# Ten weight folds computed as three products of rounded parts, and a reordered passage between two stages

### What is the reference?

```python
def _L1_cond_ref(x, A, B, adapter_ids):
    Bx = jnp.einsum('bni,bri->bnr', x, B[adapter_ids])
    return jnp.einsum('bnr,bor->bno', Bx, A[adapter_ids])

def _L1_ffn_ref(hidden_states, gate_w, bias, Wg, Wu, Wd, Sg, Su, Sd):
    x = hidden_states.reshape(-1, 512)
    scores = jax.nn.sigmoid(x @ gate_w.T) + bias
    topk_w, topk_idx = jax.lax.top_k(scores, 4)              # 4 of 16 experts
    topk_w = topk_w / (jnp.sum(topk_w, axis=-1, keepdims=True) + 1e-20)
    cw = jnp.sum(jax.nn.one_hot(topk_idx, 16, dtype=x.dtype) * topk_w[..., None], axis=1)
    g = jnp.einsum('th,eih->eti', x, Wg)                     # folded: (Bx) @ (A.T Wg.T)
    u = jnp.einsum('th,eih->eti', x, Wu)
    zw = jax.nn.silu(g) * u * cw.T[:, :, None]
    out = jnp.einsum('eti,ehi->th', zw, Wd)
    out = out + jax.nn.silu(x @ Sg.T) * (x @ Su.T) @ Sd.T    # shared expert
    return out.reshape(hidden_states.shape)

x = x + _L0_ffn_ref(_L0_cond_ref(x, L0_cond_weights, itok_B_0_15), ...)   # router of 2 of 8, low rank
x = x + _L1_ffn_ref(_L1_cond_ref(x, L1_cond_A, L1_cond_B, itok_B_3_7), ...)
```

### What was edited?

Folds 1 to 10 become three products of rounded (f32r) parts. ScalarE rounds the fold's weights to a high part, VectorE subtracts it in place to get the low part, both a step or more ahead of the fold. `aa_sb` is split once, in step 3. The adding of the bias to `xt` moves from the middle of a VectorE step to its end, one tile ahead. The early splits of the down weights move to steps 9, 12, 15 and 18. Behind the loop the ranks stand ahead of the turns, the fold pieces are dealt out anew and go to two banks in turn, and the first tile's row load, whose row is always 0, is sent without waiting for the table.

```diff
-FOLD_AT = {1: 0, 4: 1, 7: 2, 10: 3, 13: 4, 16: 5, 19: 6, 22: 7, 25: 8, 28: 9, 30: 10}
+FOLD_AT = {1: 0, 5: 1, 8: 2, 11: 3, 14: 4, 17: 5, 20: 6, 23: 7, 26: 8, 28: 9, 30: 10}
+HIGH_AT = {3: 1, 4: 2, 7: 3, 10: 4, 13: 5, 16: 6, 19: 7, 22: 8, 25: 9, 27: 10}
+LOW_AT = {4: 1, 5: 2, 8: 3, 11: 4, 14: 5, 17: 6, 20: 7, 23: 8, 26: 9, 28: 10}
...
-SPLIT_AT = {10: 0, 14: 1, 18: 2, 22: 3}
+SPLIT_AT = {9: 0, 12: 1, 15: 2, 18: 3}
...
+        def fold_bank(k):
+            return Y if k in LAST_FOLDS[1:4:2] else F
+        def evicted(k):
+            return k - 1 if k in LAST_FOLDS[2:5] else 0 if k == LAST_FOLDS[1] else k
...
# sync
-            sp.wait_ge(s["tables"], 1)
-            sp.wait_ge(s["spare_out"], 16 * SPARE)
...
+                if isinstance(u, int) and t == 0:
+                    sp.dma_start(row_t[:, 0, :], q_rows[0:P, :]).then_inc(row_in[0], 16)
+                    sp.wait_ge(s["tables"], 1)
+                    sp.wait_ge(s["spare_out"], 16 * SPARE)
+                    return
...
# scalar
+            def fold_high(k):
+                if k >= 3:
+                    act.wait_ge(s["m_mm"], k - 1)
+                act.wait_ge(st_in[k % 3], 16 * (k // 3) + 16)
+                act.copy(fold_hi[k % 2][:, :, :], stage[k % 3][:, :, :]).then_inc(s["st_hi"], 1)
...
+                if step == 3:
+                    act.wait_ge(s["aa_in"], 32)
+                    act.copy(aa_hi[:, :, :], aa_sb[:, :, :]).then_inc(s["aa_hi"], 1)
+                if step in HIGH_AT:
+                    fold_high(HIGH_AT[step])
                 if step in FOLD_AT:
                     folded(FOLD_AT[step])
...
# tensor
+            def split_fold(k):
+                pe.wait_ge(s["st_lo"], k)
+                pe.wait_ge(s["aa_lo"], 1)
+                pe.wait_ge(s["m_ready"], k)
+                for c in range(KC):
+                    last = mm_split(F[:, :], (aa_hi[:, c, :], aa_lo[:, c, :]),
+                                    (fold_hi[k % 2][:, c, :], fold_lo[k % 3][:, c, :]), c == 0, c == KC - 1)
+                last.then_inc(s["m_mm"], 1)
...
+                if step == NT - 1:
+                    rank(step - 4)
                 base(step)
-                if step >= 4:
+                if 4 <= step < NT - 1:
                     rank(step - 4)
...
-                    fold(FOLD_AT[step])
+                        fold(0)
+                    else:
+                        split_fold(FOLD_AT[step])
...
             rank(NT - 4)
             fold(f[0], [0])
+            scores(NT - 3)
             shared_gate_up(NT - 3)
-            scores(NT - 3)
             turn_x1(NT - 2)
             lora(NT - 1)
             fold(f[0], [1])
             adapter_in(NT - 2)
+            rank(NT - 3)
+            fold(f[0], [2])
             turn_x1(NT - 1)
-            rank(NT - 3)
             scores(NT - 2)
-            fold(f[0], [2, 3])
+            fold(f[0], [3])
             adapter_in(NT - 1)
-            fold(f[1], [0])
+            fold(f[1], [0, 1])
             rank(NT - 2)
             scores(NT - 1)
-            fold(f[1], [1, 2])
+            fold(f[1], [2, 3])
+            fold(f[2], [0])
+            rank(NT - 1)
+            fold(f[2], [1, 2])
             shared_down(NT - 3)
...
-            shared_down(NT - 2)
...
-            fold(f[3], [2, 3])
+            fold(f[3], [3])
+            shared_down(NT - 2)
+            fold(f[4], [0])
             shared_gate_up(NT - 1)
-            fold(f[4], [0, 1, 2])
+            fold(f[4], [1, 2, 3])
             shared_down(NT - 1)
-            fold(f[4], [3])
+            pe.wait_ge(s["m_ready"], f[3] + 1)
...
# vector
+            def fold_low(k):
+                dve.wait_ge(s["st_hi"], k)
+                low(fold_lo[k % 3][:, :, :], stage[k % 3][:, :, :], fold_hi[k % 2][:, :, :]).then_inc(s["st_lo"], 1)
...
-                    low_hw(step - 1)
-                    with_bias(step - 1)
+                    if step < NT - 1:
+                        low_hw(step - 1)
+                    else:
+                        ranked(step - 4)
+                        routing(NT, NT, step - 4)
+                        low_hw(step - 1)
...
+                if step == 0:
+                    with_bias(0)
+                if tile(step + 1):
+                    with_bias(step + 1)
...
+                if step in LOW_AT:
+                    fold_low(LOW_AT[step])
                 if step in SPLIT_AT:
                     split_low(SPLIT_AT[step])
...
             sum_x1(NT - 2)
             low_hw(NT - 1)
-            with_bias(NT - 1)
...
-            shared_low(NT - 3)
             ranked(NT - 1)
             routing(NT, NT, NT - 1)
-            sum_out(NT - 3)
+            shared_low(NT - 3)
...
-            shared_z(NT - 2)
+            sum_out(NT - 3)
...
             dve.tensor_scalar(tab[:, :, 2], ts[:, 2, :], 16.0, None, ALU.mult).then_inc(s["tab_ready"], 1)
+            shared_z(NT - 2)
             shared_low(NT - 2)
```

More of the change, by code:

```diff
@@ L77, in adaln_ffn_kernel @@
         tile_e, tile_row, tile_new = (tiles[n:n + 1, :] for n in range(3))
+        with ExitStack() as ahead:
+            ahead.enter_context(nc.sbuf_tensor("m_front", [P, E1 - KC - 2, GU], F32))
+            aa_hi, aa_lo = (ahead.enter_context(nc.sbuf_tensor(n, [P, KC, NA * R], F32R)) for n in ("aa_hi", "aa_lo"))
+            fold_hi0 = ahead.enter_context(nc.sbuf_tensor("fold_hi0", [P, KC, GU], F32R))
         m_all = sb("m_all", [P, E1, GU])
@@ L152, in adaln_ffn_kernel @@
         ab_sb = sb1("ab_sb", [P, KC, NA * R])
-        stage = [sb1(f"stage{b}", [P, KC, GU]) for b in range(3)]
+        stage, fold_lo = [], []
+        for b in range(3):
+            with nc.sbuf_tensor(f"stage{b}", [P, KC, GU], F32) as place:
+                stage.append(place)
+            fold_lo.append(sb1(f"fold_lo{b}", [P, KC, GU], F32R))
         aa_sb = sb1("aa_sb", [P, KC, NA * R])
+        fold_hi = fold_hi0, sb1("fold_hi1", [P, KC, GU], F32R)
         part_i = sb1("part_i", [P, 1], I32)
@@ L190, in adaln_ffn_kernel @@
             "made", "consts", "cond_in", "small_in", "cond_row", "gl0_in", "lb0_in", "ab_in", "aa_in", "wsh_in",
-            "base_hi", "base_lo", "lb0_split", "wsh_hi", "wsh_lo", "gate_q_mm", "gate_q_ready", "pad_and", "pad_ready",
+            "base_hi", "base_lo", "lb0_split", "aa_hi", "aa_lo", "st_hi", "st_lo", "wsh_hi", "wsh_lo", "gate_q_mm", "gate_q_ready", "pad_and", "pad_ready",
             "filled", "spare_out", "bd_ready", "xb_ready", "hwT_hi", "yT_mm", "yT_ready", "yT_hi", "yT_lo", "h_mm", "d_ready",
@@ L488, in folded @@
                 act.wait_ge(s["m_mm"], k + 1)
-                act.copy(m_sh[:, :] if FOLDS[k] == E1 else m_all[:, FOLDS[k], :], F[:, :]).then_inc(s["m_ready"], 1)
+                act.copy(m_sh[:, :] if FOLDS[k] == E1 else m_all[:, FOLDS[k], :], fold_bank(k)[:, :])\
+                    .then_inc(s["m_ready"], 1)
+            def fold_high(k):
[3 more added lines that the diff above has]
+                act.copy(fold_hi[k % 2][:, :, :], stage[k % 3][:, :, :]).then_inc(s["st_hi"], 1)
             def high(e):
@@ L564, in _ @@
                     high(SPLIT_AT[step])
+            f = LAST_FOLDS
             turned_hw(NT - 1)
+            exp_and_rows(NT - 3)
             shared_tanh(NT - 3)
-            exp_and_rows(NT - 3)
             turned_x1(NT - 2)
@@ L572, in _ @@
             exp_and_rows(NT - 2)
-            folded(LAST_FOLDS[0])
+            folded(f[0])
             exp_and_rows(NT - 1)
             shared_high(NT - 3)
-            folded(LAST_FOLDS[1])
+            folded(f[1])
+            folded(f[2])
             shared_tanh(NT - 2)
-            folded(LAST_FOLDS[2])
             shared_high(NT - 2)
-            folded(LAST_FOLDS[3])
+            folded(f[3])
             shared_tanh(NT - 1)
             shared_high(NT - 1)
-            folded(LAST_FOLDS[4])
+            folded(f[4])
             act.preload_act_table(ACT.Silu)
@@ L653, in fold @@
                     pe.wait_ge(st_in[k % 3], 16 * (k // 3) + 16)
-                    if k >= 1:
-                        pe.wait_ge(s["m_ready"], k)
+                    if evicted(k) >= 1:
+                        pe.wait_ge(s["m_ready"], evicted(k))
                 for c in chunks:
-                    last = mm(F[:, :], aa_sb[:, c, :], stage[k % 3][:, c, :], c == 0, c == KC - 1)
+                    last = mm(fold_bank(k)[:, :], aa_sb[:, c, :], stage[k % 3][:, c, :], c == 0, c == KC - 1)
                 if chunks[-1] == KC - 1:
                     last.then_inc(s["m_mm"], 1)
+            def split_fold(k):
[6 more added lines that the diff above has]
+                last.then_inc(s["m_mm"], 1)
             def turn_y(t):
@@ L812, in _ @@
             adapter_in(NT - 2)
+            rank(NT - 3)
+            fold(f[0], [2])
             turn_x1(NT - 1)
-            rank(NT - 3)
             scores(NT - 2)
-            fold(f[0], [2, 3])
+            fold(f[0], [3])
             adapter_in(NT - 1)
-            fold(f[1], [0])
```

(45 more changed lines are left out.)

### What did one profiled run look like?

One profiled execution on the slowest core, in us unless ns is written; L12 is line 12 of the kernel. 1 busy time (PEld: TensorE's weight loads), 2 busy tenths in 40 slices (PEclk: granted clock), 3 DMA queues, 4 the chain that ended last, 5 costly groups with the idle time before them and its releaser, 6 DMA issues.

```text
span 743.8 us, 19588 instructions
## 1 busy us (share of the span) xinstructions
PE 718.4 (97%) x4315; PEld 610.9 (82%) x4316; DVE 487.9 (66%) x1900; ACT 348.4 (47%) x965; POOL 421.5 (57%) x372
## 2 busy tenths in 40 slices
PE   8999999999999999998899999999999999999994
PEld 7878897888989788887458887888888888888883
DVE  4557676766877576677649865666666666566662
ACT  3323332332333233232239756666666666666663
POOL 5323654545645454445617638687645766767675
PEclk9999999999999999999999999999999999999998
DMA  6685332423323133137735749899876989888797
GB/s 212 246 315 191 92 122 64 126 70 111 120 90 120 33 121 108 45 132 263 254 124 73 95 60 138 112 141 134 113 93 89 134 107 138 116 116 107 104 126 102
DMA packets 67348, 94.09 MB, mean 126 GB/s; under 512 B 30432, under 2 KB 33120, under 8 KB 65120
## 3 DMA queue, kind: packets, MB, share of 16 engines
q0 software_dynamic: 26544, 41.96, 39.7%
q1 hardware_dynamic: 40752, 51.51, 22.4%
HBM read 39.63 MB, written 53.81 MB: 126 GB/s over the span
## 4 chain that ended last, share of the span: by engine, by line
PE 86%; DVE 5%; issue 3%; DMA 3%; ACT 2%; SPq 0%; POOLq 0%; POOL 0%; DVEq 0%; ACTq 0%
PE bank L644 82%; PE bank L861 2%; PE bank L697 1%; DMA out<-y_sb,tok_i 1%; DMA wrow<-in_cond_w,cond_row 1%; DMA out<-x 1%; DVE x L1064 1%; DVE xt L946 1%; DVE z_lo L899 0%; SPq L308 0%; PE bank L690 0%; DVE sg L1070 0%; ACT x1T L509 0%; ACT yT L484 0%; POOLq L63 0%
## 5 line engine op out<-in xcount | busy, mean ns | idle before, releaser
L470 POOL DMA_INDIRECT out<-y_sb,tok_i x143 | 233.1, 1630 | 122.2 <-DMA out<-y_sb,tok_i 62.8
L400 POOL DMA_INDIRECT q_rows<-rows,slot_i x128 | 129.2, 1009 | 153.1 <-issue 131.6
L644 PEld LDWEIGHTS bank<-qxT,m_tile 128*128 128x128 f32 x1144 | 148.3, 191 | 20.1 <-issue 9.5
L644 PE MATMUL bank<-qxT,m_tile 128*128 128x128 f32 x1144 | 151.7, 275 | 3.8 <-issue 2.6
L636 ACT ACTIVATE y_sb<-bank,row_t 128x512 f32<-128x512 f32 x143 | 98.5, 689 | 89.9 <-PE bank L644 85.6
L644 PE MATMUL bank<-wd_hi,z_hi 128*128 x286 | 124.4, 435 | 0.0
L644 PE MATMUL bank<-wd_lo,z_hi 128*128 x286 | 112.4, 393 | 0.0
L644 PE MATMUL bank<-wd_hi,z_lo 128*128 x286 | 112.4, 393 | 0.0
L1230 DVE TENSOR_TENSOR z<-sg,bank 128x256 f32<-128x256 f32 x143 | 60.1, 420 | 48.9 <-ACT sg L590 48.5
L899 DVE TENSOR_TENSOR z_lo<-z,z_hi 128x256 fp32r<-128x256 f32 x175 | 73.4, 420 | 0.5 <-ACT z_hi L521 0.5
L1267 DVE SCALAR_TENSOR_TENSOR tok_i<-row_t 128x1 uint32<-128x1 f32 x143 | 22.8, 159 | 73.4 <-ACT y_sb L636 73.4
(11 more groups left out here) (168 smaller groups left out, 1363.1 us busy)
## 6 DMA issues: line engine op xcount, KB each, us to landing
stage<-in_gate_up SPq DMA_DIRECT2D x17, 1024.0 KB, 6.7
xt<-in_x SPq DMA_DIRECT2D x32, 256.0 KB, 2.9
out<-x SPq DMA_DIRECT2D x30, 256.0 KB, 3.3
wd_raw<-in_down SPq DMA_DIRECT2D x14, 512.0 KB, 5.7
q_rows<-pad_big SPq DMA_DIRECT2D x16, 330.0 KB, 6.9
row_t<-q_rows SPq DMA_DIRECT2D x143, 10.0 KB
out<-y_sb,tok_i POOLq DMA_INDIRECT x143, 5.4
q_rows<-rows,slot_i POOLq DMA_INDIRECT x128, 2.6
```

The lines of the kernel that those rows point to most:

```text
L400: pool.indirect_dma_start(out=q_rows, out_offset=bass.IndirectOffsetOnAxis(ap=slot_i[:, t % U, k:k + 1], axis=0), in_=rows[:, t % U, k, :] ...
L470: pool.indirect_dma_start(out=out, out_offset=bass.IndirectOffsetOnAxis(ap=tok_i[:, p:p + 1], axis=0), in_=y_sb[:, p, :], in_offset=None, ...
L644: return pe.matmul(o, lhsT, rhs, start=start, stop=stop)
```

### How long did it take before?

| | |
|---|---|
| time, median of 3 runs | 746.32 us (745.19 to 746.47) |
| the profiled execution's own time | 745.59 us |
| its span | 743.8 us |
| TensorE products busy | 718.4 us (97% of the span) |
| VectorE busy | 487.9 us (66%) |
| ScalarE busy | 348.4 us (47%) |
| GpSimd busy | 421.5 us (57%) |
| mean granted TensorE clock | 0.995 of full speed |
| shares of the chain that ended last | TensorE 86%, VectorE 5%, issue 3%, DMA 3%, ScalarE 2% |
| products of the folds (stage, aa_sb) | 136 instructions, 63.1 us busy, 1.4 us of idle time ahead of them, ended by ScalarE's eviction to m_all |
| TensorE busy, 120 to 160 us | 38.72 of 40 us |
| TensorE busy, 340 to 360 us | 17.44 of 20 us |
| TensorE busy, 360 to 400 us | 36.03 of 40 us |
| TensorE busy, 400 to 740 us | 331.36 of 340 us |

### What did the forecast say?

The prediction took TensorE to bound both stages. From 746.3 us it took 6 for the folds, added 1.5 for stalls and took 2 for the passage, giving 739.8 us, with a range of 736.5 to 744.3.

### What happened to the run time?

Change in run time: -1.3%.

| | before | after |
|---|---|---|
| time, median (4 runs each) | 746.39 us | 735.92 us (734.79 to 738.09) |
| ratio of after to before | | 0.9869, 95% interval 0.985 to 0.9889 |
| the profiled execution: time / span | 745.59 / 743.8 us | 735.34 / 733.6 us |

The account below looks back on a forecast made before the run.

Parts of the forecast that it names:

- TensorE bounds the first stage, so shorter folds count in full: Both stages: TensorE sets the pace, so shorter first-stage products count in full while VectorE and ScalarE stay ahead.
- 0.6 us saved a fold: First stage: an f32 fold costs 3.43 us, a split one about 2.84; ten save 6 us.
- VectorE's 2.9 us of bias and subtraction just fit into its wait for TensorE: Steps with a fold: VectorE's wait of 3.84 us shrinks to 3.2, and the new work needs 2.9.
- About 1.5 us lost by TensorE waiting for the first subtraction and for the splits of down weights: Step 4 and splits in steps without a fold: only these stall TensorE, together about 1.5 us.
- The moved bias: Steps with a fold, on VectorE: about 0.6 us, counted within the 2.9 us that just fits.
- The passage, 2 us net: Between the stages: two banks, ranks ahead of turns and more fold pieces give back about 2.5 us, 2 net.
- The loss at the handover: End of the passage: with no piece behind the last shared down product, some 0.8 us of waiting comes back.
- The second stage doesn't move: Second stage: bound by TensorE, it shouldn't change; nothing in the sum.

### Why was the prediction right or wrong?

The prediction had the direction, the main term and the bottleneck, and missed by 4 us: it gave 739.8 us, 6.5 below before, and the kernel lost some 10. The measured median of 735.92 us lies 0.6 us under the lower end of the stated range, 736.5 us; the measured ratio, 0.9869, times the 746.32 us that it started from gives that end itself. The main cause of the gain is the ten cheaper weight folds, 4.9 us net of their preparation, then the passage between the two stages, 3.6 us. The points in turn:

- **TensorE bounds the first stage, so shorter folds count in full. Right, and the main cause.** A step with an f32 fold took 12.91 us, one with three products of rounded parts 12.21 to 12.27. With the ten folds alone put back to f32, the first stage took 4.9 us more and the kernel 743.1 us, a ratio of 0.994 to the kernel before where the full change has 0.9869. That is the largest single part of the gain.
- **0.6 us saved a fold. A little small.** It is 0.67, so 6.7 us for ten. The prediction took for a split fold the 2.84 us of twelve base products of the same shape. From its first start to the next group the split fold took just that, 2.84 us. But the first product behind it, also of rounded parts, then took 0.22 us to the next start, where behind a small f32 product it takes 0.32, so the step grew by some 2.75 us only. The Trainium skill, page "FP8 and Floating Point Precision", section "TensorE Precision Notes", says that a true f32 product is four passes. If each product of rounded parts is one pass, three of the four passes of the measured 3.43 us would be 2.6, an estimate by that page; the trace agrees in direction and lies 0.15 to 0.2 above.
- **VectorE's 2.9 us of bias and subtraction just fit into its wait for TensorE. Right.** The subtraction took 2.28 to 2.55 us (2.3 was estimated), and in step 8 the next sum started 0.2 us behind it. With the bias back in its old place, and so 0.8 us less work there, steps with a fold took the same 12.2 us: VectorE held nothing up.
- **About 1.5 us lost by TensorE waiting for the first subtraction and for the splits of down weights. This step had the mechanism wrong, and its size was near by luck.** The changed kernel's own stalls came to 4.9 us: the first subtraction, in step 4 with no fold beside it, cost 2.05 us, and the steps behind the four splits stood 2.9 us above steps of their kind. The prediction didn't credit the stalls of the old kernel, and these were 3.96 us in steps 9 to 23, mostly because two splits were queued on ScalarE behind a fold's eviction: VectorE waited 4.65 us for one and then delayed the next step. The two errors nearly cancel: the net loss was 1.0 us. With only the four splits moved, the kernel before lost 2.47 us in its first stage and took 745.02 us (ratio 0.9973). So moving the splits was a gain, seen in the trace of before only if one asks why two steps with a fold and a split took 13.92 and 13.93 us where the others with a fold took 12.91.
- **The moved bias. Counted as work that fits, not as a loss, and it is one in the first stage.** With it alone put back, the first stage took 2.16 us less and the passage 0.17 us more. Where a split or the first subtraction stands without a fold beside it, the bias ahead of it delays the next sum. This took back 1.7 us of what the moved splits had gained and is 0.7 of the first subtraction's 2.05.
- **The passage, 2 us net. Too small, and the largest part of the miss: 1.6 us.** It gave 3.64. Of 4.4 us of waits the forecast counted on saving 2.5; the net gain and the longer handover together make 4.5 us saved. Its own figures, 2.5 less 0.8 at the handover, make 1.7 and not 2. With the old order and one bank put back, but the bias left out of VectorE's chain, the passage took 2.68 us more. With one bank in the new order it took 1.68 us more, as two waits of 0.77 us. So what was undervalued is that two banks do away with both waits for ScalarE's eviction and the new order with both long waits for VectorE (1.64 and 1.39 us; 0.94 and 1.60 with the old order back). The loss at the handover was right: the wait for the first row's spread grew from 0.61 to 1.46 us, 0.85 where 0.8 was forecast.
- **The first tile's row load, sent without waiting for the table. Not in the sum, rightly.** With that wait alone put back the passage took 40.50 us instead of 40.45: the row is first needed behind VectorE's last sum.
- **The second stage doesn't move. Right within its scatter:** 362.15 and 361.70 us.

The sum as measured in the spans: folds -6.7, stalls of the splits -1.1, first subtraction +2.05, small differences of early steps and start -0.4, passage -3.6, second stage -0.45, together -10.2 us. Against the forecast of -6.5 the miss is 3.7 us: 1.6 in the passage, 0.7 in the folds, 0.5 in the stalls, and 0.9 in stretches that were put at nothing.

### What carries over to other kernels?

Where TensorE is the bottleneck and a neighbour engine has a hole beside each f32 product, three products of rounded parts are worth it: here the saving counted in full, and the preparation was free where it stood in that hole (the one subtraction without a fold beside it cost 2 us, 0.7 of them through the bias ahead of it). Before pricing a change's new stalls, list the steps of the old kernel that are longer than their kind; what the change moves may already be costing there. Work that is queued on a helper engine behind an eviction inherits the wait for that eviction, and so does the engine that needs it: here VectorE stood 4.65 us for a split, and TensorE's next step came a microsecond late. And judge a forecast by its terms: two errors that cancel, as in the stalls here, hide in a sum.

### What did the runs show of the hardware?

Once in every profiled execution, about 67 to 69 us into the second stage, TensorE waits between two tiles for more than a microsecond, and how long differs with the execution. A shorter and a longer wait end differently. With the folds back in f32 the wait was 2.12 us; with the bias back 3.04 us:

```profile
446.09 1.13 PE L681 MATMUL bank<-qxT,m_tile 128*128 128x128 f32 x8 [2.12 <-issue]
```

```profile
439.16 1.67 PE L686 MATMUL bank<-qxT,m_tile 128*128 128x128 f32 x8 [3.04 <-ACT qxT L644]
```

The busy times by windows show the granted clock (PEclk, the third number from the right; the number behind the comma is TensorE's busy time in the 2 us). Around the wait of 2.12 us it stays whole:

```profile
444.00:446.00 2.00, 0.00 (x0) 0.00 (x0) 0.59 (x3) 1.42 (x4) 1.70 (x2) 1.00 1.03 121
446.00:448.00 2.00, 1.91 (x13) 1.81 (x14) 1.23 (x5) 1.13 (x3) 1.70 (x2) 1.00 0.99 109
```

Behind the wait of 3.04 us it is halved, from 2.4 to 1.2 GHz, for about 3 us:

```profile
439.00:441.00 2.00, 1.84 (x10) 1.87 (x11) 1.00 (x5) 0.88 (x3) 1.70 (x2) 0.64 0.94 122
441.00:443.00 2.00, 2.00 (x7) 1.52 (x6) 1.50 (x5) 0.71 (x3) 1.70 (x2) 0.50 1.13 142
443.00:445.00 2.00, 2.00 (x15) 1.82 (x14) 0.44 (x2) 1.38 (x4) 1.70 (x2) 1.00 1.07 145
```

With the first row load behind the table again, the wait was 3.05 us and the clock stayed halved for about 7 us:

```profile
442.00:444.00 2.00, 2.00 (x10) 2.00 (x10) 0.96 (x4) 0.69 (x1) 1.70 (x2) 0.50 0.96 124
444.00:446.00 2.00, 2.00 (x7) 1.61 (x6) 1.36 (x4) 0.84 (x3) 1.69 (x2) 0.50 1.06 138
446.00:448.00 2.00, 2.00 (x9) 1.81 (x9) 0.16 (x1) 0.69 (x1) 1.70 (x2) 0.50 1.09 136
```

| kernel | that wait | clock behind it | second stage, first turn to end |
|---|---|---|---|
| before | 1.42 us | whole | 362.15 us |
| after | 1.65 | whole | 361.70 |
| folds in f32 | 2.12 | whole | 362.15 |
| splits moved alone | 2.68 | halved | 363.90 |
| old passage | 2.79 | halved | 364.32 |
| bias back | 3.04 | halved | 364.24 |
| row load waits | 3.05 | halved | 365.16 |
| one bank | 3.10 | halved | 364.97 |

The three executions with the shorter wait have a second stage of about 362 us, the other five one of 364 to 365. The longer wait and the slower clock come together, so their shares were not separated; the longest stage, 365.16 us, is the one where the clock stayed halved for 7 us and not 3. The Trainium skill, page "TensorE: Matmul & The Clock Gate", section "Part 1: The HAM clock gate", says that an idle TensorE drops to its slow clock and that activity releases it; the rows agree, with 0.50 of the full clock behind the five longer waits and 1.00 behind the three shorter ones. This scatter of 2 to 3 us is as large as most effects studied here, which is why parts of the change were read from stretches and not from whole times. What sets the length of that wait in an execution stays open; in the one with the bias back it stood beside a wait of ScalarE for an adding DMA of 4.34 us.
